# The mask of 12 of 32 score banks added by VectorE, a bias product over all rows, and a new order

**Profile.** One profiled execution on the slowest core, in us unless ns is written; L12 is line 12 of the kernel. 1 busy time (PEld: TensorE's weight loads), 2 busy tenths in 40 slices (PEclk: granted clock), 3 DMA queues, 4 the chain that ended last, 5 costly groups with the idle time before them and its releaser, 6 DMA issues. The chain is left out here.

```text
span 1002.3 us, 16614 instructions
## 1 busy us (share of the span) xinstructions
PE 938.0 (94%) x4760; PEld 562.7 (56%) x4844; DVE 792.9 (79%) x2055; ACT 628.9 (63%) x1201; POOL 605.9 (60%) x567
## 2 busy tenths in 40 slices
PE   3489999999999999999999999999999999999764
PEld 3345556556665665656565555666556555645343
DVE  6386797797978888897988879797888889797651
ACT  1135475676766667675866667676666767576653
POOL 1027776565766657566765756576665756767711
PEclk9689999999999999999999999999999999999986
DMA  3897757537574754737565663756475473721011
GB/s 124 148 160 147 148 107 148 106 76 142 92 164 84 164 106 100 137 73 168 99 147 104 126 144 68 151 96 159 85 168 106 94 139 76 149 33 43 4 39 43
DMA packets 68749, 111.98 MB, mean 112 GB/s; under 512 B 5682, under 2 KB 23347, under 8 KB 68659
## 3 DMA queue, kind: packets, MB, share of 16 engines
q1 hardware_dynamic: 68658, 110.92, 54.1%
HBM read 51.65 MB, written 8.39 MB: 60 GB/s over the span
## 5 line engine op out<-in xcount | busy, mean ns | idle before, releaser
L568 DVE CUSTOM_DVE_ANT_0 a_bank<-a_bank,mask_a 128x512 f32<-128x512 f32 x512 | 352.8, 699 | 145.0 <-PE a_bank L812 140.8
L426 ACT ACTIVATE probs<-score_bank 128x512 f32<-128x512 f32 x512 | 303.8, 597 | 226.5 <-PE score_bank L837 209.2
L312 POOL TENSOR_TENSOR psums<-psums,probs 128x512 f32<-128x512 f32 x256 | 336.0, 1336 | 60.2 <-ACT probs L426 60.0
L837 PE MATMUL score_bank<-q_st,k_st 98*128 98x512 f32 x512 | 298.4, 584 | 0.0
L308 POOL TENSOR_TENSOR psums<-probs 128x512 f32<-128x512 f32 x128 | 174.5, 1391 | 114.1 <-ACT probs L426 114.1
L812 PE MATMUL a_bank<-k_st,q_st 96*128 96x512 f32 x512 | 220.9, 433 | 19.2 <-DMA k_st<-k_l 12.3
L836 PE MATMUL score_bank<-mask_t,ident_bf 128*128 128x512 bf16 x428 | 166.3, 389 | 1.0 <-ACT probs L426 0.8
L812 PEld LDWEIGHTS a_bank<-k_st,q_st 96*128 96x128 f32 x512 | 98.5, 193 | 92.7 <-DVE maxes L568 49.4
L853 PE MATMUL o_bank<-probs,v 128*32 128x512 f32 x1024 | 136.4, 605 | 1.4 <-ACT probs L426 1.4
L836 PEld LDWEIGHTS score_bank<-mask_t,ident_bf 128*128 128x128 bf16 x512 | 49.6, 97 | 151.3 <-issue 94.5
L910 PE MATMUL m_bank<-rows,g_pT 128*128 128x256 f32 x512 | 125.2, 390 | 0.8 <-ACT g_pT L476 0.8
(11 more groups left out here) (96 smaller groups left out, 1339.3 us busy)
## 6 DMA issues: line engine op xcount, KB each, us to landing
adj_in<-in_adj SPq DMA_DIRECT2D x16, 1024.0 KB, 7.9
q_st<-q_h SPq DMA_DIRECT2D x64, 256.0 KB, 5.7
k_st<-k_h SPq DMA_DIRECT2D x64, 256.0 KB, 6.6
adj_in<-in_adjT SPq DMA_DIRECT2D x16, 1024.0 KB, 10.8
xT_in<-in_xT SPq DMA_DIRECT2D x16, 512.0 KB, 6.0
q_st<-q_l SPq DMA_DIRECT2D x32, 256.0 KB, 5.6
k_st<-k_l SPq DMA_DIRECT2D x32, 256.0 KB, 8.3
rows<-in_x SPq DMA_DIRECT2D x16, 512.0 KB, 4.0
```

Source lines behind the costliest of these rows:

```text
L312: pool.tensor_tensor(psums[:, j, :], psums[:, j, :], probs[u % 2][:, j, :], ALU.add).then_inc(add_done, 1)
L426: act.activation(probs[u % 2][:, j, :], score_bank[c % 2][:], ACT.Exp, scale=SCALE).then_inc(exp_done, 1)
L568: dve.tensor_tensor_reduce(a_bank[n % 2][:], a_bank[n % 2][:], mask_a[b % 2][:, t, :], 1.0, -3.0e38, ALU.add, ALU.max, maxes[:, t, h:h + 1 ...
L837: pe.matmul(bank, k_st[b % 2][0:KR, h, t * P:(t + 1) * P], q_st[b % 2][0:KR, h, :], start=False, stop=True).then_inc(sb_ready, 1)
```

**Timings so far.**

- time, median of 3 runs: 1002.34 us (1001.87 to 1006.78)
- the profiled execution: time, span: 1003.99 us, 1002.3 us
- mean granted TensorE clock: 0.974
- PE busy: 938.0 us (94%)
- DVE busy: 792.9 us (79%)
- ACT busy: 628.9 us (63%)
- POOL busy: 605.9 us (60%)

**Reference program.**

```python
def layer0(x, adj):                      # 16 batches, n = 512, d = 256, 8 heads of 32
    q, k, v = heads(x @ Wq + bq), heads(x @ Wk + bk), heads(x @ Wv + bv)
    logits = einsum("bqhd,bkhd->bhqk", q, k) / sqrt(32)
    logits = where(adj > 0, logits, -1e9)
    out = einsum("bhqk,bkhd->bqhd", softmax(logits), v).reshape(16, 512, 256) @ Wo + bo
    return relu(out)

def layer1(x, adj):
    h = einsum("bnf,of->bno", x, W)
    e = leaky_relu(h @ a1 + swapaxes(h @ a2, 1, 2), 0.2)
    e = where(adj == 0, -1e9, e)
    return elu(einsum("bnm,bmf->bnf", softmax(e, axis=2), x))

x = layernorm(x + layer0(x, adj))
x = layernorm(x + layer1(x, adj))
```

**Modification.** In 12 of the 32 score banks of a batch (`ADDED`) the product of identity and mask is left out, and VectorE adds the mask to the bank in place (`add_mask`) before the exponential. The bias product of `project_out` runs over 128 rows (all but two zero) and a repeated row of 256 instead of over two rows of 512. In the beginning the load of the first adjacency comes behind the weights, and `fold` (with VectorE's `take_fold`) comes after the first projections. The order of all engines and the order of the transfers are new, and one stage is added at the end (`LAST`); `denominators` of the first head group comes right behind a `weigh`.

```diff
-FIRST, LAST = -5, 20
+FIRST, LAST = -5, 21
...
-        thin = sb("thin", [32 + 2 * HG, N], F32R)
-        bias_rows, m_parts = thin[0:2, :], thin[32:32 + 2 * HG, :]
-        ones_r = ones[0:2, :].bitcast(F32R)
+        m_parts = sb("m_parts", [2 * HG, N], F32R)
+
+        bias_rows = sb("bias_rows", [P, 1, D], F32R)
...
+            ("qk", 3, 0), ("av", 0, -3), ("v", 1, 0), ("den", 0, -1), ("f2", 0, -2), ("av", 1, -3),
+            ("qk", 0, 1), ("max", 0, 0), ("qk", 1, 1), ("v", 0, 1), ("pT", 0, -2), ("den", 1, -1),
+            ("pT", 1, -2), ("pT", 2, -2), ("qk", 2, 1), ("pT", 3, -2), ("wo", 0, -1), ("max", 1, 0),
+            ("wo", 1, -1),
...
+        ADDED = (1, 3, 7, 9, 11, 15, 17, 19, 23, 25, 27, 31,)
...
+                if b == 0 and i == 1:
+                    load_next(1)
                 if b == 0 and i == 3:
+                    sp.wait_ge(c_zero, 1)
                     sp.wait_ge(c_bias, 3)
                     for r, part in ((0, b_high), (1, b_low)):
-                        for k in range(2):
-                            sp.dma_start(thin[r:r + 1, k * D:(k + 1) * D].bitcast(F32),
-                                         part.bitcast(F32)).then_inc(d_rows, 16)
+                        sp.dma_start(bias_rows[r:r + 1, 0, :].bitcast(F32), part.bitcast(F32)).then_inc(d_rows, 16)
...
-            sp.dma_start(adj_in[:], adj[0].rearrange("(t p) m -> p t m", p=P)).then_inc(d_adj, 16)
...
+            sp.dma_start(adj_in[:], adj[0].rearrange("(t p) m -> p t m", p=P)).then_inc(d_adj, 16)
 
             for s in range(FIRST, LAST):
-                stack(s + 4, 0); load_rows(s + 2); load_xT(s + 5); stack(s + 4, 1); load_adjT(s + 4); store(s)
-                stack_max(s + 3, 1); stack(s + 4, 2); stack(s + 4, 3); load_adj(s + 5); stack_max(s + 4, 0)
+                stack(s + 3, 3); load_adj(s + 4); stack_max(s + 3, 0); stack(s + 4, 0); load_xT(s + 5)
+                stack(s + 4, 1); load_rows(s + 2); stack(s + 4, 2); stack_max(s + 3, 1); store(s)
+                load_adjT(s + 4)
...
+            pool.memset(bias_rows[:].bitcast(F32), 0.0).then_inc(c_zero, 1)
...
-                act.wait_ge(sb_ready, b * CH + c + 1)
+                if c in ADDED:
+                    act.wait_ge(added_done, b * len(ADDED) + ADDED.index(c) + 1)
+                else:
+                    act.wait_ge(sb_ready, b * CH + c + 1)
...
+            def add_mask(b, u, j):
+                if not here(b):
+                    return
+                c, t = HG * u + j, u % NT
+                bank = score_bank[c % 2][:]
+                dve.wait_ge(sb_ready, b * CH + c + 1)
+                dve.tensor_tensor(bank, bank, mask_t[b % 2][:, t, :], ALU.add).then_inc(added_done, 1)
...
+            def take_fold():
+                dve.memset(k_st[0][3 * HD:KR, :, :].bitcast(F32), -1.0)
+                dve.memset(k_st[1][3 * HD:KR, :, :].bitcast(F32), -1.0)
+                dve.wait_ge(c_fold, 1)
+                dve.tensor_copy(w12[:], o_bank[0][:].rearrange("p (k d) -> p k d", k=2))
+                dve.tensor_tensor(b_row, o_bank[1][0:1, 0:D], bo_row, ALU.add).then_inc(c_bias, 1)
+                dve.wait_ge(c_bias, 1)
+                dve.tensor_copy(b_high, b_row).then_inc(c_bias, 1)
+                dve.wait_ge(c_bias, 2)
+                dve.tensor_tensor(b_low, b_row, b_high.bitcast(F32), ALU.subtract).then_inc(c_bias, 1)
...
+                add_mask(s - 1, 1, 3); maximum(s - 1, 30); normalise(s - 2, 1); maximum(s - 1, 31)
+                low_part(s, 2)
+                if s == 0:
+                    take_fold()
+                maximum(s, 0); moments2(s - 4, 1); maximum(s, 1); add_mask(s - 1, 2, 1); residual(s - 2, 0)
+                maximum(s, 2); moments1(s - 2, 0); maximum(s, 3); add_mask(s - 1, 2, 3); residual(s - 2, 1)
+                mask_graph(s); moments1(s - 2, 1); graph_invert(s - 3); maximum(s, 4); maximum(s, 5)
+                add_mask(s - 1, 3, 3); low_part(s, 3); maximum(s, 6); maximum(s, 7); graph_column(s - 2, 0, 0)
+                maximum(s, 8); add_mask(s - 1, 4, 1); maximum(s, 9); maximum(s, 10); graph_column(s - 2, 0, 1)
+                graph_column(s - 2, 0, 2); graph_column(s - 2, 0, 3); maximum(s, 11); graph_column(s - 2, 1, 0)
+                add_mask(s - 1, 4, 3); graph_column(s - 2, 1, 1); maximum(s, 12); graph_column(s - 2, 1, 2)
+                graph_column(s - 2, 1, 3); mask_keys(s); turn_sums(s - 1, 0); maximum(s, 13)
+                graph_maximum(s - 2, 0); maximum(s, 14); graph_maximum(s - 2, 1); add_mask(s - 1, 5, 3)
+                invert(s - 1, 0); maximum(s, 15); maximum(s, 16); graph_maximum(s - 2, 2); add_mask(s - 1, 6, 1)
+                maximum(s, 17); graph_maximum(s - 2, 3); maximum(s, 18); add_mask(s - 1, 6, 3)
+                graph_shift(s - 2); maximum(s, 19); low_part(s + 1, 0); turn_back(s - 1, 0); maximum(s, 20)
+                elu_low(s - 3, 0); maximum(s, 21); normalise(s - 1, 0); maximum(s, 22); add_mask(s - 1, 7, 3)
+                elu(s - 3, 0); maximum(s, 23); low_part(s + 1, 1); maximum(s, 24); add_mask(s, 0, 1)
+                maximum(s, 25); moments2(s - 3, 0); maximum(s, 26); add_mask(s, 0, 3); mask_rows(s + 1)
+                turn_sums(s - 1, 1); elu_low(s - 3, 1); maximum(s, 27); elu(s - 3, 1); maximum(s, 28)
+                invert(s - 1, 1); maximum(s, 29); turn_back(s - 1, 1)
...
-                pe.matmul(bank, ident_bf[:], mask_t[b % 2][:, t, :], start=True, stop=False)
-                pe.matmul(bank, k_st[b % 2][0:KR, h, t * P:(t + 1) * P], q_st[b % 2][0:KR, h, :], start=False,
+                if c not in ADDED:
+                    pe.matmul(bank, ident_bf[:], mask_t[b % 2][:, t, :], start=True, stop=False)
+                pe.matmul(bank, k_st[b % 2][0:KR, h, t * P:(t + 1) * P], q_st[b % 2][0:KR, h, :], start=c in ADDED,
                           stop=True).then_inc(sb_ready, 1)
...
-                        pe.wait_ge(d_rows, 64)
-                    pe.matmul(bank[:], ones_r, bias_rows, start=True, stop=False)
+                        pe.wait_ge(d_rows, 32)
+                    pe.matmul(bank[:].rearrange("p (k d) -> p k d", k=2), ones[:].bitcast(F32R),
+                              bias_rows[:].to_broadcast([P, 2, D]), start=True, stop=False)
...
+                project(s, 3, 0); scores(s - 1, 3, 1); row_scores(s, 5); scores(s - 1, 3, 2); project(s, 3, 1)
+                scores(s - 1, 3, 3); weigh(s - 1, 2); row_scores(s, 6); scores(s - 1, 4, 0); row_scores(s, 7)
+                graph_sum(s - 3, 0, 0); row_scores(s, 8); scores(s - 1, 4, 1); project_v(s, 1, 0)
+                row_scores(s, 9); scores(s - 1, 4, 2); row_scores(s, 10); graph_sum(s - 3, 0, 1)
+                row_scores(s, 11); scores(s - 1, 4, 3); project_v(s, 1, 1); scores(s - 1, 5, 0)
+                row_scores(s, 12); weigh(s - 1, 3); denominators(s - 1, 0); scores(s - 1, 5, 1)
+                row_scores(s, 13); spread_f2(s - 2); scores(s - 1, 5, 2); row_scores(s, 14); scores(s - 1, 5, 3)
+                weigh(s - 1, 4); graph_sum(s - 3, 1, 0); row_scores(s, 15); scores(s - 1, 6, 0)
+                row_scores(s, 16); graph_sum(s - 3, 1, 1); scores(s - 1, 6, 1); row_scores(s, 17)
+                scores(s - 1, 6, 2); project(s + 1, 0, 0); row_scores(s, 18); project(s + 1, 0, 1)
+                scores(s - 1, 6, 3); row_scores(s, 19); scores(s - 1, 7, 0); turn_max(s, 0); row_scores(s, 20)
+                weigh(s - 1, 5); scores(s - 1, 7, 1); row_scores(s, 21); project(s + 1, 1, 0)
+                scores(s - 1, 7, 2); row_scores(s, 22); project(s + 1, 1, 1); scores(s - 1, 7, 3)
+                row_scores(s, 23); weigh(s - 1, 6); row_scores(s, 24); scores(s, 0, 0); project_v(s + 1, 0, 0)
+                scores(s, 0, 1); row_scores(s, 25); weigh(s - 1, 7); row_scores(s, 26); scores(s, 0, 2)
+                project_v(s + 1, 0, 1); scores(s, 0, 3); row_scores(s, 27); turn_graph(s - 2, 0)
+                denominators(s - 1, 1); turn_graph(s - 2, 1); row_scores(s, 28); scores(s, 1, 0)
+                turn_graph(s - 2, 2); project(s + 1, 2, 0); scores(s, 1, 1); row_scores(s, 29); scores(s, 1, 2)
+                project(s + 1, 2, 1); scores(s, 1, 3); row_scores(s, 30); weigh(s, 0); row_scores(s, 31)
+                turn_graph(s - 2, 3); scores(s, 2, 0)
+                if s == -1:
                     fold()
...
+                row_scores(s + 1, 0); weigh(s, 1); row_scores(s + 1, 1); project_out(s - 1, 0, 0)
+                scores(s, 2, 1); project_out(s - 1, 0, 1); row_scores(s + 1, 2); scores(s, 2, 2)
+                row_scores(s + 1, 3); turn_max(s, 1); project_out(s - 1, 1, 0); scores(s, 2, 3)
+                project_out(s - 1, 1, 1); row_scores(s + 1, 4); scores(s, 3, 0)
```

More of the change, by code:

```diff
@@ L120, in build_program @@
                                                    sem("c_fold"))
-        c_spread, c_bias = sem("c_spread"), sem("c_bias")
+        c_spread, c_bias, c_zero = sem("c_spread"), sem("c_bias"), sem("c_zero")
         qk_ready, v_ready = sem("qk_ready"), sem("v_ready")
```

(68 more changed lines are left out.)

**Predicted.** The prediction took TensorE to set the pace before and VectorE, at 55 to 56 us a batch, after. From 1002 us it took 15 for the batches and 8 for the beginning: 979 us, range 958 to 1002.

**Outcome.** Change in run time: +0.97%.

| | before | after |
|---|---|---|
| time, median | 1003.47 us | 1013.51 us |
| ratio, 95% interval | | 1.0097 (1.0076 to 1.0118) |
| profiled execution, span | 1002.3 us | 1011.8 us |
| PE busy | 938.0 us | 908.6 us |
| DVE busy | 792.9 us | 917.2 us |

A forecast was written before the change was run, and what follows sets the result against it.

The forecast's parts named there:

- TensorE's saving: Steady part: without twelve mask products a batch and with a cheaper bias product, TensorE's own limit falls by about 3 us, to 54.
- Taking the mask products away: TensorE, steady batches: one mask product is worth about 0.22 us, so twelve a batch make 2.6 us.
- The bias product and the rest of the new order: TensorE: half of the bias product's 0.42 us saved, twice a batch; fewer tile-shape changes around the denominators perhaps 0.1.
- The addition's price: VectorE, steady batches: twelve additions at 0.6 us (overlapping) to 688 ns each, 7.2 to 8.3 us a batch.
- VectorE's demand: Steady part: 48 us a batch plus the additions make 55 to 56 us, so the limit moves to VectorE.
- The beginning: Before the first scores: with fold and mask load behind the projections they start earlier, taken as 8 us.
- The first batches: No separate term: covered by the general gain of 1 us a batch, 15 us in all.
- The way to the other side: Steady part: VectorE delivers additions late, TensorE waits for banks; period 58 us, about 1018 us without beginning gain; slower 0.11.

**Why the prediction was wrong.**

The prediction was 979 us, with a range up to 1002; the kernel took 1013.5. The main cause of the outcome is that the additions fill VectorE, so that the steady part, where most of the gain was to come from, gains almost nothing: VectorE is busy 412.69 of 420 us there, and the period is 57.0 us after 57.34, while TensorE alone would allow 54.2. With the additions cut to 32 columns, and everything else as changed, the kernel took 974.96 us; with the mask back on TensorE and everything else as changed it took 1002.4. That the kernel became slower, and not only as fast as before, was made in the beginning and the first batches: the first exponential of batch 3 comes 13.7 us later than before.

Of the span, 23 us less were forecast and 9.5 more measured, a miss of 32.5. By the first exponentials 11.5 of it lie in the beginning (8 less forecast, 3.5 more measured), 13.2 in the first three batches (3 less, 10.2 more), 7.1 in eleven steady batches (11 less, 3.9 less) and 0.7 behind them. The steps one by one:

- TensorE's saving came out as a sum: a limit of 54 us a batch was forecast, and with narrow additions the period is 54.24. Its parts offset each other, which was luck. Taking the mask products away, forecast at 2.6 us, was worth 1.8 (with all of them back, and no additions, the period is 56.03), although one such product is worth 0.23 us in the trace, as forecast. The bias product and the rest of the new order, forecast at 0.5, were worth 1.3 (57.34 to 56.03), although the bias product, said to halve from 0.42 us, only fell to 0.34.
- The addition's price was right: 7.2 to 8.3 us a batch were forecast, and 136.8 us over 16 batches are 8.6 us by busy time, 7.5 from start to start.
- VectorE's demand, forecast at 55 to 56 us, came out at 56.0 (412.69 of 420, of a period of 57.0). The step that failed is the size of what follows from it: of a limit at 55 to 56 a gain of 1 us a batch, 15 in all, was taken. The demand came out at its upper end, VectorE still idles 1 us a batch, and so the period fell by only 0.34 us, 3.9 us over eleven batches.
- What the prediction did not look for is time that VectorE loses beside GpSimd, which would have been the room for the additions. GpSimd delays VectorE where it reads two tensors of SBUF: the graph mask took 1233 ns instead of 1043, the ELU's first operation 1144 instead of 702, its second 1044 instead of 895, together 1.9 us a batch. Other lines became shorter by almost as much, so without the additions VectorE needs 48.5 us a batch after 48.2, and this did not upset the sum. But with GpSimd's sums cut to 64 columns the two ELU operations took 665 and 685 ns, VectorE needed 52.2 us a batch, the period was 54.16 and the time 972.8 us, with all additions at full length. The Trainium skill states this contention in "SBUF — State Buffer", section "Who interferes with whom": a VectorE instruction with two SBUF inputs contends with a GpSimd instruction that reads SBUF, one with at most one SBUF input outside the 2-port modes does not. The traces agree: the maximum of the scores, with one input in PSUM, stayed at 692 ns. The same section counts `tensor_scalar` among those that can contend, in a 2-port mode. Here one of 128x4 took 1091 ns in the mean, and 154 with the narrow sums.
- The beginning was forecast 8 us shorter, and the first exponential came 3.5 us later. The step that failed: of the fold only TensorE's part was followed. VectorE's part, with two memsets of 3.47 us, was moved to just ahead of the first maximum, behind an idle wait of 11.56 us. With these moved into that wait the first maximum came at 30.0 us instead of 40.3, the first exponential at 57.4 us, 7.9 earlier than in the kernel before, and the time was 1004.3.
- The first batches were taken to gain 1 us each like the others. From the first exponential of batch 0 to that of batch 3 the changed kernel takes 159.2 us, before 149.0. With the mask back alone it is 161.2, so the additions do not cost this; what else was changed does. Which part of it was not tried. The windows show a granted clock of 0.85 between 60 and 90 us and of 0.97 between 120 and 180, where it was 1.00 before; with GpSimd's sums cut these batches take 155.0 us.
- The way to the other side was named: a VectorE nearly full, TensorE waiting for banks, a period of 58 us and 1018 us. From the measured 57.34 such a period would add only about 10 us, to 1012; the steady part did not get slower at all, so that the nearness of 1018 to the time is luck. Its mechanism was there in part: of 14.4 us that TensorE pauses between 180 and 600 us it waits 5.9 for score banks, and 6.8 for maxima. The way from TensorE over VectorE to ScalarE with two banks does not cost by itself: with it kept and the additions cut to 32 columns the time was 974.96 us. It passes VectorE's delays on.

The parts do not add up one by one. The mask back on TensorE gave 11 us alone, VectorE's part of the fold put earlier 9; together they make 1002.8 us, since the period rose from 56.03 to 56.87. In every steady batch the ELU's first operation took 1.87 us there instead of 0.68, beside a sum of GpSimd in both cases, and TensorE waited 0.56 us for the maximum behind it. Why the two kernels fall into these different meetings stays open. With six additions instead of twelve the time was 1004.1 us, although neither engine was full (58.81 and 56.16 of 60 us): a graph mask of 1.81 us beside GpSimd made one addition late, and behind it TensorE waited 1.19 us a batch for score banks. That this wait goes when the delay goes was not tried.

**What to carry to other kernels.**

Work moved off a full engine is worth only the room left on the one that takes it, and that room is counted at the period that is hoped for, not at the old one. Here VectorE had 9 us of idle time in a batch of 57.3 us, but only 6 in one of 54.2, and 7.5 us were moved into it to save 2.8; the receiver became the limit. Before work is moved, look for time that the receiver loses beside another engine: shorter sums on GpSimd made more room here than the additions took beyond it. When a beginning is reordered, follow each moved part on every engine that has a share in it: one statement of VectorE ahead of another was worth 9 us.

**What the runs showed of the hardware.**

- A VectorE operation on 128x4 elements took 1.09 us in the mean beside GpSimd's full sums and 154 ns beside short ones. In the changed kernel it took 170 ns where GpSimd was idle and up to 1222 ns where it was not, 1.05 us more; the ELU operations on 128x512 took at most 693 and 1864 ns, 1.17 us more. The delay does not shrink with the operation.
- Two kernels with the same steady program settled, in the one trace of each, into periods of 56.03 and 56.87 us, by a different beginning alone, and kept them to the end.
- On a full VectorE the tails of its operations cost next to nothing: the read of the maximum (137 to 141 ns in either row) held VectorE alone for 28 ns of its time before and 4 ns after, from start to start, in eight steady batches.
